# Loading x a second time, already feature-major, in place of transposing it on TensorE

**Profiler page.** One profiled execution on the slowest core, in us unless ns is written; L12 is line 12 of the kernel. 1 busy time (PEld: TensorE's weight loads), 2 busy tenths in 40 slices (PEclk: granted clock), 3 DMA queues, 4 the chain that ended last, 5 costly groups with the idle time before them and its releaser, 6 DMA issues.

```text
span 792.1 us, 10947 instructions
## 1 busy us (share of the span) xinstructions
PE 782.1 (99%) x4110; PEld 670.6 (85%) x4110; DVE 457.2 (58%) x1155; ACT 323.4 (41%) x504; POOL 110.8 (14%) x134
## 2 busy tenths in 40 slices
PE   8999999999999999999999999999999999999996
PEld 7888888888888888888888888888888888888886
DVE  4895376744666446764467535575465753656335
ACT  5673614435243442435325253252622536134120
POOL 4735010200111001200012001020010200102001
PEclk9999999999999999999999999999999999999999
DMA  9700000100001000010000000010000100000000
GB/s 346 300 27 1 0 1 1 54 2 0 1 1 53 0 0 0 0 53 0 0 0 26 26 0 0 0 53 0 0 0 0 53 0 0 0 0 27 0 1 29
DMA packets 10678, 20.90 MB, mean 26 GB/s; under 512 B 672, under 2 KB 8992, under 8 KB 9248
## 3 DMA queue, kind: packets, MB, share of 16 engines
q1 hardware_dynamic: 9808, 19.79, 6.8%
q10 hardware_dynamic: 848, 0.80, 0.3%
HBM read 16.40 MB, written 4.19 MB: 26 GB/s over the span
## 4 chain that ended last, share of the span: by engine, by line
PE 97%; DVE 2%; DMA 0%; issue 0%; ACT 0%; POOL 0%; POOLq 0%; DVEq 0%
PE main L1072 59%; PE main L1041 13%; PE side L950 4%; PE side L1089 4%; PE side L949 4%; PE side L948 4%; PE main L1089 3%; PE side L970 2%; PE main L1259 1%; PE side L1014 1%; PE side L1259 1%; PE side L1181 0%; DMA x_tok<-in_x 0%; PE side L1216 0%; PE side L1189 0%
## 5 line engine op out<-in xcount | busy, mean ns | idle before, releaser
L1072 PE MATMUL main<-hid_hi,w 128*128 128x512 f32 x1024 | 400.8, 391 | 0.0
L1072 PE MATMUL main<-hid_lo,w 128*128 128x512 f32 x1024 | 399.2, 390 | 0.0
L1072 PEld LDWEIGHTS main<-hid_lo,w 128*128 128x128 f32 x1024 | 192.4, 188 | 38.7
L1072 PEld LDWEIGHTS main<-hid_hi,w 128*128 128x128 f32 x1024 | 192.4, 188 | 38.6
L442 ACT ACTIVATE hid_new<-main,scales 128x512 f32<-128x512 f32 x128 | 88.1, 689 | 324.2 <-PE main L1072 323.8
L691 DVE CAST hid_hi<-hid_new 128x512 fp32r<-128x512 f32 x128 | 55.9, 437 | 247.6 <-ACT hid_new L442 247.1
L602 DVE TENSOR_TENSOR hid_lo<-hid_new,hid_hi 128x512 fp32r<-128x512 f32 x128 | 90.2, 705 | 4.4
L1041 PE MATMUL main<-fT_lo,w 128*128 128x512 f32 x224 | 87.2, 389 | 0.0
L1041 PE MATMUL main<-fT_hi,w 128*128 128x512 f32 x224 | 87.2, 389 | 0.0
L417 ACT ACTIVATE gated<-main,scales 128x512 f32<-128x512 f32 x56 | 38.6, 690 | 78.3 <-PE main L1041 78.3
L329 POOL TENSOR_TENSOR att_rstd<-att_var_eps,neg_half 128x2 f32<-128x2 f32 x16 | 11.0, 688 | 321.3 <-DVE att_var_eps L724 321.3
(11 more groups left out here) (155 smaller groups left out, 1049.1 us busy)
## 6 DMA issues: line engine op xcount, KB each, us to landing
w_raw<-in_h SPq DMA_DIRECT2D x8, 1024.0 KB, 19.0
x_tok<-in_x SPq DMA_DIRECT2D x7, 512.0 KB, 3.9
out<-y_tok SPq DMA_DIRECT2D x7, 512.0 KB, 2.9
w_raw<-in_w SPq DMA_DIRECT2D x3, 1024.0 KB, 9.9
x_tok<-in_x ACTq DMA_DIRECT2D x1, 256.0 KB, 3.9
x_tok<-in_x SPq DMA_DIRECT2D x1, 256.0 KB, 3.6
dense_raw<-in_ov SPq DMA_DIRECT2D x1, 256.0 KB, 4.1
dense_raw<-in_qk ACTq DMA_DIRECT2D x1, 256.0 KB, 4.8
```

Of the source, the lines that this page charges most:

```text
L1072: last = pe.matmul(main[o % 4][:, :], w_tile(f"h{n}", k, o * P, P), x, start=start, stop=stop)
```

**Starting point.**

| | before |
|---|---|
| median of three runs | 793.72 us |
| the profiled execution: its own time, and its span | 793.89 us, 792.1 us |
| granted TensorE clock | 0.999 |
| PE busy | 782.1 us, 99% |
| DVE busy | 457.2 us, 58% |
| ACT busy | 323.4 us, 41% |
| GpSimd (POOL) busy | 110.8 us, 14% |
| chain that ended last | PE 97%, DVE 2% |

**Task.**

```python
x = L0_attn_input_data                       # (8, 512, 256)
# attention, on xn = layernorm(x)
scores = einsum('bsd,de,bte->bst', xn, qk, xn) / 16     # causal
att = einsum('bst,btd,de->bse', softmax(scores), xn, ov)
x = x + layernorm(att)
# feed-forward, on f = layernorm(x); tlin(x, w, s) = x @ w.T * s
h = silu(tlin(f, w1, s1)) * tlin(f, w2, s2)  # 1024 wide
h = gelu(tlin(h, h1, s))
h = gelu(tlin(h, h2, s))
x = x + layernorm(tlin(h, w3, s3))
```

**Patch.** From chunk 1 on x is loaded twice more beside `x_tok`: as tokens x features into `n_tok`, for the statistics alone, and as features x tokens into `x_feat`, from a second input that holds x transposed. `x_feat` and `x_rows` lie over `v_hi` and `v_lo`. Means and roots (128 partitions x 8 numbers) are written to memory and read back with all 1024 of them on every partition (`x_rows`). DVE then norms `x_feat` in place: two subtractions and two multiplications of 128 x 512. The transposes of x leave PE from chunk 1 on; chunk 0 is as before. The statistics of x of chunk f + 2 are taken in layer 0 of the body of f, in the place of the passes over `y_tok` (`norm_out_apply`), which go behind that layer; `keep_resid` goes from there into hidden layer 1. `load_x` waits as before, but its data are now needed only when the attention's output is added.

```diff
@@ sync
+            def load_n(a):
+                sp.dma_start(n_tok[:, :].rearrange("p (j d) -> p j d", j=TT),
+                             x_in[a, :, :].rearrange("(j p) d -> p j d", p=P)).then_inc(n_loaded, 16)
+
+            def load_feat(a):
+                sp.dma_start(x_feat[:, :].rearrange("p (k s) -> p k s", k=DT),
+                             xT_in[a, :, :].rearrange("(k p) s -> p k s", p=P)).then_inc(feat_loaded, 16)
+
+            def spread_rows(a):
+                sp.wait_ge(rstd_set["x"], 2 * a + 2)
+                sp.dma_start(rows_kept.rearrange("(p m) -> p m", p=P), moments["x"][:, :]
+                             ).then_inc(rows_written, 16)
+                sp.wait_ge(rows_written, 16 * a)
+                sp.dma_start(x_rows[:, :], rows_kept.partition_broadcast(P)).then_inc(rows_loaded, 16)
...
+            with sp.Fori(2, CHUNKS) as a:
+                sp.wait_ge(att_psum, 2 * a)
+                load_feat(a)
+                sp.wait_ge(fT_psum, DT * a - DT)
+                load_n(a)
+                spread_rows(a)
+                store(sp, a - 2)
+                load_x(a)
@@ scalar, body
-                h(1, 0, 1, 2, 3)
+                h(1, 0, 1)
...
                 for k in range(DT):
-                    high(col(xT_hi, k), side[k][:, :], xT_psum, DT * a + k + 1, xT_hi_set)
+                    high(col(xT_hi, k), col(x_feat, k), feat_normed, DT * f + k + 1, xT_hi_set)
+                h(1, 2, 3)
@@ vector
+            def norm_feat(f, a):
...
+                dve.wait_ge(feat_loaded, 16 * a)
+                dve.wait_ge(rows_loaded, 16 * a)
+                for k in range(DT):
+                    dve.tensor_tensor(tokens(x_feat, k * S), tokens(x_feat, k * S),
+                                      tokens(x_rows, 0, 2 * S, 0), ALU.subtract
+                                      ).then_inc(feat_centred, 1)
+                for k in range(DT):
+                    dve.wait_ge(feat_centred, DT * f + k + 1)
+                    dve.tensor_tensor(tokens(x_feat, k * S), tokens(x_feat, k * S),
+                                      tokens(x_rows, 0, 2 * S, 1), ALU.mult
+                                      ).then_inc(feat_normed, 1)
@@ vector, body
+                norm_feat(f, a)
+                if not second:
+                    h(1, 1)
                 for k in range(DT):
-                    low(col(xT_lo, k), side[k][:, :], col(xT_hi, k), xT_hi_set,
+                    low(col(xT_lo, k), col(x_feat, k), col(xT_hi, k), xT_hi_set,
                         DT * f + k + 1, xT_lo_set)
+                if not second:
+                    keep_resid(f)
+                h(1, 2, 3)
...
-                    if o == 4:
-                        norm_out_apply(f, 0)
-                    if o == 5:
-                        norm_out_apply(f, 1)
+                    if o in (4, 5) and b is not None:
+                        x_stats(b, o - 4)
                 first_low(f, HT - 1)
-                dve.wait_ge(out_set, TT * f + TT)
-                keep_resid(a)
+                for half in range(2):
+                    norm_out_apply(f, half)
@@ tensor
             def to_scores(f, a, full):
                 for o in range(HEAD, 4):
                     hidden(f, 1, o, full)
-                transposes(a, "x", xT_psum)
```

More of the change, by code:

```diff
@@ L8, with sandwich_kernel @@
 P = 128
-def sandwich_kernel(nc, x_in, qk_in, ov_in, w1_in, w2_in, h1_in, h2_in, w3_in,
+def sandwich_kernel(nc, x_in, xT_in, rows_kept, qk_in, ov_in, w1_in, w2_in, h1_in, h2_in, w3_in,
                     scales_in, w3_scale_in, out):
@@ L88, in sandwich_kernel @@
     dense_raw = place("dense_raw", 2 * DT * D, over=y_at)[0]
+    x_feat = place("x_feat", DT * S, over=v_hi_at)[0]
+    x_rows = place("x_rows", 2 * S, over=v_hi_at + TT * D * 4)[0]
     TRI0 = [0, P, 3 * P, 6 * P]
@@ L128, in sandwich_kernel @@
         var_eps[n] = place(f"{n}_var_eps", TT)[0]
-        rstd[n] = place(f"{n}_rstd", TT)[0]
+        rstd[n] = (place(f"{n}_rstd", TT)[0][:, :] if n != "x" else
+                   moments[n][:, :].rearrange("p (j m) -> p j m", m=2)[:, :, 1])
     def w_tile(name, k, first, cols):
@@ L178, in sandwich_kernel @@
         x_loaded, out_stored = sem("x_loaded"), sem("out_stored")
+        n_loaded, feat_loaded = sem("n_loaded"), sem("feat_loaded")
+        rows_written, rows_loaded = sem("rows_written"), sem("rows_loaded")
+        feat_centred, feat_normed = sem("feat_centred"), sem("feat_normed")
         dense_loaded, scales_loaded = sem("dense_loaded"), sem("scales_loaded")
@@ L293, in _ @@
                 raw_weights(0, FLAG_PIECES[0])
+            sp.wait_ge(fT0_psum, 2)
+            load_n(1)
             read_flag(sp, low_any, 1)
@@ L296, in _ @@
                 raw_weights(1, FLAG_PIECES[1])
+            sp.wait_ge(hi0_set[1], HT)
+            sp.wait_ge(lo0_set[1], HT)
+            load_feat(1)
+            spread_rows(1)
             load_x(1)
@@ L301, in _ @@
                 raw_weights(2, range(len(pieces)))
[L302 to L305, removed]
+            with sp.Fori(2, CHUNKS) as a:
[6 more added lines that the diff above has]
+                load_x(a)
+            store(sp, CHUNKS - 2)
             store(sp, CHUNKS - 1, 0, 2)
@@ L379, in first, with body @@
                     first_parts(o)
-            def body(f, a):
+            def body(f, a, b):
                 if a is not None:
-                    roots("x", a)
-                    if isinstance(f, int):
+                    if isinstance(f, int) and f == 0:
+                        roots("x", a)
                         pool.wait_ge(xT_lo_set, DT)
@@ L394, in body @@
                     roots("out", f)
+                    if b is not None:
+                        roots("x", b)
                     for j in range(TT):
@@ L400, in _ @@
             first()
[L401 to L404, removed]
+            body(0, 1, 2)
+            with pool.Fori(1, CHUNKS - 2) as i:
+                body(i, i + 1, i + 2)
+            body(CHUNKS - 2, CHUNKS - 1, None)
+            body(CHUNKS - 1, None, None)
         @block.scalar
@@ L544, in h @@
                         hidden(f, layer, o)
-                h(1, 0, 1, 2, 3)
+                h(1, 0, 1)
                 if a is None:
-                    h(1, 4, 5, 6, 7)
+                    h(1, *range(2, HT))
                     h(2, *range(HT))
@@ L646, in y_tile, with x_stats, tokens @@
                 return col(y_tok, j, D)
[L648 to L656, removed]
+            def x_stats(a, h):
+                dve.wait_ge(n_loaded, 16 * a)
+                norm_stats("x", a, h, n_tile)
+                add_eps("x", a, h)
+            def norm_feat(f, a):
+                def tokens(t, c, width=S, m=None):
+                    part = t[:, c:c + width]
+                    if m is None:
+                        return part.rearrange("p (j q) -> p j q", j=TT)
+                    return part.rearrange("p (q j m) -> p j q m", j=TT, m=2)[:, :, :, m]
+                dve.wait_ge(feat_loaded, 16 * a)
[9 more added lines that the diff above has]
+                                      ).then_inc(feat_normed, 1)
             def first_gated(f, o):
@@ L735, in add_att @@
                 dve.wait_ge(rstd_set["att"], 2 * a + h + 1)
+                if h == 0 and not (isinstance(a, int) and a == 0):
+                    dve.wait_ge(x_loaded, 16 * a)
                 for j in (2 * h, 2 * h + 1):
@@ L792, in keep_resid @@
             def keep_resid(a):
+                if not (isinstance(a, int) and a == 0):
+                    dve.wait_ge(out_set, TT * a)
                 dve.wait_ge(att_shift_set, a + 1)
@@ L845, in first, with flag_sums, body @@
                 shifts(0)
[L846 to L851, removed]
+            def flag_sums(i):
+                sum_low([s for s in DVE_SUMS if sums[s][0] in FLAG_PIECES[2]][i])
+            def body(f, a, b):
                 def h(layer, *tiles):
@@ L854, in h @@
                         hidden(f, layer, o)
[L857 to L865, removed]
+                second = isinstance(f, int) and f == 0
+                if second:
+                    for half in range(2):
+                        x_stats(a, half)
+                    keep_resid(f)
+                    flag_sums(0)
+                h(1, 0)
                 if a is None:
-                    h(1, *range(2, HT))
+                    keep_resid(f)
+                    h(1, *range(1, HT))
                     h(2, *range(HT))
@@ L875, in body @@
                     return
[L876 to L881, removed]
+                if second:
+                    flag_sums(1)
+                    h(1, 1)
+                norm_feat(f, a)
+                if not second:
+                    h(1, 1)
                 for k in range(DT):
-                    low(col(xT_lo, k), side[k][:, :], col(xT_hi, k), xT_hi_set,
+                    low(col(xT_lo, k), col(x_feat, k), col(xT_hi, k), xT_hi_set,
```

(22 more changed lines are left out.)

**After the run.** The edit saved 0.6% of the run time.

The changed kernel takes 788.88 us (median of 4 runs, 788.81 to 789.22), beside 793.64 us (4 runs, 793.51 to 794.14) for the kernel before. The ratio is 0.994 with an interval of 0.9922 to 0.9957: 4.8 us, or 0.6%, faster.

The account below looks back on a forecast made before the run. TensorE, busy 782.1 of 792.1 us, was taken as the bound. Seven transpose sets of 0.89 us, 6.2 us, leave 787.5 of 793.7 us; with 0.3 us allowed for waits, 787.8 us, range 786.7 to 789.8 us.

Parts of the forecast that it names:

- TensorE bounds the kernel, so what moves elsewhere is free until TensorE has to wait: Where the change acts: TensorE, busy 782.1 of 792.1 us, sets the time; work moved to VectorE, GpSimd or DMA costs nothing.
- The trip of means and roots through memory is off the path: Writing and reading back the rows takes an estimated 6 to 8 us; queries need normed x five 3.6 us tiles after layer 0.
- Layer 0 is the tight place, 0.3 us allowed for waits: VectorE nearly gapless there, 229.7 to 241.1; last low half moves to about 241.7, PE wants it at 241.9; 0.3 us in all.
- The argument that the norm of x runs where VectorE sits idle 1 to 2.5 us per tile: VectorE's added norm passes fall in a stretch where it sits idle 1 to 2.5 us per tile.
- A pass of the norm takes about 0.7 us: On VectorE, four passes of 0.35 us go and four of about 0.7 us come.
- The sum: Seven chunks' transpose sets at 0.89 us make 6.2 us: 793.7 to 787.5 us, with 0.3 us allowed for waits, 787.8 us.
- The other side: Layer 0 backlog or late rows before hidden tile 1 cost PE over 0.9 us in each chunk: 795 us; chance slower 0.03.

**Why the prediction was right, and which of its terms was off.**

**The main cause.** The kernel got faster because eight 128x128 transposes in each of seven chunks left the stream of the engine that sets the time. The trace had one set at 0.88 to 0.89 us and seven at 6.2 us. With only the transposes put back, their result unused, the kernel took 794.35 us against 788.88: they are worth at least the whole gain of 4.8 us. The gain would have been 1.1 to 1.2 us larger but for one wait of TensorE.

**TensorE bounds the kernel, so what moves elsewhere is free until TensorE has to wait.** Right, with VectorE 33.5 us busier and 11 MB more to move. In the six later chunks TensorE never waited; in the first of the seven it did.

**The trip of means and roots through memory is off the path.** Right. The write landed in 1.4 us and the read in 3.6, 5.0 together, less than the 6 to 8 us estimated. In a steady chunk the read was issued at 239.4 us, so it landed near 243.0, and the norm started at 244.5. With the rows read a second time, about 3.6 us more, the norm of a steady chunk waited 2.39 us and the kernel took 789.52 us, 0.6 us more and not seven times 3.6; what TensorE lost, 0.9 us by the trace, it lost in chunk 1.

**Layer 0 is the tight place, 0.3 us allowed for waits.** This is the step that missed, in place and in size. Layer 0 is the first layer of the feed-forward part, where the statistics of x took the place of shorter passes. There the last low half of its results was put at about 241.7 us on the old clock, against TensorE's need at 241.9. It ended at 240.45 in the new trace, where TensorE is 1.24 us further on, so 241.7 it was, and no wait came of it. The wait came once, in chunk 1: 1.01 us in which the queries stood until the flag on the weights' low parts was set. The argument that the norm of x runs where VectorE sits idle 1 to 2.5 us per tile was read from a steady chunk. In chunk 1 VectorE also sums the weights' low halves for that flag, and one sum of 2.28 us stood right ahead of the norm. ScalarE's order puts the high half of x, two hidden tiles and the flag behind that norm.

**A pass of the norm takes about 0.7 us.** Undersized: each took 1.14 us, so four took 4.3 us, with their small overlap, and not 2.8, because one operand is read at every eighth number. Read in order, with the wrong values, a pass took 0.68 us. Either correction alone removes the wait: with that sum moved to where VectorE was idle the kernel took 787.71 us, with the rows read in order 787.79, both 1.1 to 1.2 us under the changed kernel. The Trainium skill, Vector Engine (DVE) Microarchitecture Reference, The SBUF access granule: adjacent pairs, says that a port keeps its full rate only while its consecutive elements come in runs of at least two neighbouring 4-byte words. The trace agrees: 1.14 us against 0.68.

**The sum.** Seven sets come to 6.2 us, less the wait of 1.01 to 5.2; 4.8 were measured. In the pair of traces, whose spans differ by 5.3 us, the start of the program was 0.5 us shorter in the changed kernel and the end 0.4 us longer, and this closes the sum. Neither belongs to the change: the changed kernel and its four variants have the same instructions there, and in their traces TensorE's 31st matmul starts at 8.3 to 8.8 us and the last one 6.4 to 6.8 us ahead of the end; the kernel before lies inside both ranges. Without the wait the gain was 793.66 - 787.71 = 5.95 us. What is left over, 0.2 to 0.4 us in the medians, is no larger than that scatter and was not traced to a cause.

The predicted 787.8 us was 1.1 us too low: 0.7 of it is the wait (1.01 us against 0.3 allowed), the rest the left-over. That the kernel without the wait took 787.71 us, so near the forecast, is in part luck: the 0.3 us allowed for layer 0, where nothing was lost, stands where the runs have an untraced 0.2.

**The other side.** The way to a slower kernel was a backlog of over 0.9 us in each of the seven chunks, priced at 795 us. Seven times 0.9 would have given 793.8, no gain and no loss; 795 takes 1.07 a chunk. It did not come: a wait of that size came in one chunk.

**What to carry to other kernels.**

- Where one engine is busy 99% of the span, price what leaves its stream from start to start of its neighbours (1.34 us less two steps), not by the durations of overlapping records, and multiply by the chunks.
- Check the room on the engines that take the work over in every body that differs, not only in the steady one. Here the first body had a weight check that the loop lacks, and it took 1.01 of 6.2 us. Order counts there as much as the amount of work: one sum moved into an idle stretch gave the time back, and so did shorter passes.
- Spreading per-token numbers over all partitions through memory took 1.4 and 3.6 us here and cost nothing once it was issued well ahead. Reading them in order took 0.68 us a pass in place of 1.14; a layout that does so with the right values was not run.
- The second input, x transposed, is made ahead of the program. The 4.8 us hold nothing of what making it costs.

**What the runs showed of the hardware that was not expected.**

Beside GpSimd's rounding of weights, VectorE's passes over SBUF take three to five times as long. While GpSimd casts 128x2048 pieces (64.02 to 74.71 us in the changed kernel), VectorE's cast of a hidden tile goes from 0.43 to 2.12 us and its subtraction from 0.69 to 2.26 (timelines of POOL and of DVE, changed kernel):

```profile
64.02 10.69 POOL L380 CAST w<-w_raw 128x2048 fp32r<-128x2048 f32 x5 [14.49 <-DVE xT_lo L644]
```

```profile
66.50 2.12 DVE L748 CAST hid_hi<-hid_new 128x512 fp32r<-128x512 f32 x1
68.66 2.26 DVE L644 TENSOR_TENSOR hid_lo<-hid_new,hid_hi 128x512 fp32r<-128x512 f32 x1
...
75.17 1.28 DVE L646 SCALAR_TENSOR_TENSOR qT_lo<-side,qT_hi 128x512 fp32r<-128x512 f32 x2
76.37 0.41 DVE L748 CAST hid_hi<-hid_new 128x512 fp32r<-128x512 f32 x1
```

Right after GpSimd ends, the cast is back at 0.41 us. The kernel before had the same window (62.92 to 72.84) with one hidden tile slowed in it, and there the passes that read one operand from PSUM ran inside the window at their usual 0.64 us each (timelines of POOL and of DVE, kernel before):

```profile
62.92 9.92 POOL L342 CAST w<-w_raw 128x2048 fp32r<-128x2048 f32 x5 [7.26 <-DVE xT_lo L602]
```

```profile
66.97 2.26 DVE L602 TENSOR_TENSOR hid_lo<-hid_new,hid_hi 128x512 fp32r<-128x512 f32 x1
69.16 1.27 DVE L604 SCALAR_TENSOR_TENSOR qT_lo<-side,qT_hi 128x512 fp32r<-128x512 f32 x2
```

The changed kernel has more slowed tiles, since ScalarE and VectorE come to them later. TensorE waited for none of them. No run took GpSimd's casts away, so that they are the cause is read from where the slow passes begin and end in both kernels. The Trainium skill, GPSIMD Engine Reference, Specifications, lists the SBUF interfaces as shared with VectorE, with contention when a VectorE instruction is in a two-port mode or has two SBUF inputs. The trace agrees for the subtraction, which has two such inputs and took 3.3 times as long, and for the PSUM pass, which has one and kept its time. The cast took 4.9 times as long with one input; whether it ran in a two-port mode no run here shows.
